# Clearing the second stack of queries early, with single score banks and a fourth bank for the maxima

**Trace summary.** One profiled execution on the slowest core, in us unless ns is written; L12 is line 12 of the kernel. 1 busy time (PEld: TensorE's weight loads), 2 busy tenths in 40 slices (PEclk: granted clock), 3 DMA queues, 4 the chain that ended last, 5 costly groups with the idle time before them and its releaser, 6 DMA issues.

```text
span 926.2 us, 15743 instructions
## 1 busy us (share of the span) xinstructions
PE 819.0 (88%) x4908; PEld 536.8 (58%) x4909; DVE 648.3 (70%) x1378; ACT 471.3 (51%) x781; POOL 537.2 (58%) x609
## 2 busy tenths in 40 slices
PE   4796999479999988998998989899988999899996
PEld 3685765244545544454544534445567878788885
DVE  6685987468898878987886956946534556456545
ACT  3452226255755655655654646565753443466641
POOL 7994222357778775888876977755140524244334
PEclk9998999879999999999999998989999999999999
DMA  6469529915333793432973201131379901233318
GB/s 225 144 190 244 193 86 198 163 57 167 122 115 82 169 182 116 132 108 63 233 177 115 75 35 41 69 102 67 106 242 240 257 22 63 87 104 103 106 41 267
DMA packets 101260, 122.87 MB, mean 133 GB/s; under 512 B 15703, under 2 KB 81818, under 8 KB 99994
## 3 DMA queue, kind: packets, MB, share of 16 engines
q1 hardware_dynamic: 97774, 113.46, 46.0%
q0 software_dynamic: 3408, 8.43, 2.6%
HBM read 57.66 MB, written 61.71 MB: 129 GB/s over the span
## 4 chain that ended last, share of the span: by engine, by line
PE 35%; issue 23%; POOL 21%; DMA 9%; DVE 6%; SPq 4%; ACT 2%; POOLq 0%; DVEq 0%; ACTq 0%
POOL qkp L971 6%; PE mx L1822 3%; PE o L1933 3%; POOL avp L1008 3%; PE st L1917 3%; DMA mraw<-wmoe 3%; POOL avp L990 2%; DMA ain<-sa 2%; PE pg L2024 2%; PE pu L2013 1%; POOL mraw L1029 1%; PE pg L2025 1%; PE pg L2026 1%; SPq L701 1%; SPq L770 1%
## 5 line engine op out<-in xcount | busy, mean ns | idle before, releaser
L1437 DVE TENSOR_REDUCE mxp<-mx 128x1 f32<-128x512 f32 (+1 forms) x468 | 287.9, 661 | 97.1 <-PE mx L1822 78.1
L1233 ACT ACTIVATE pt<-st 128x1024 f32<-128x1024 f32 (+3 forms) x320 | 274.2, 894 | 158.6 <-PE st L1917 90.0
L1822 PE MATMUL mx<-ks,qs 128*128 128x512 f32 (+3 forms) x640 | 228.0, 409 | 9.9 <-DVE mxp L1437 7.1
L1917 PE MATMUL st<-qs,ks 128*128 128x512 f32 (+3 forms) x640 | 197.4, 394 | 40.4 <-ACT pt L1233 34.1
L1822 PEld LDWEIGHTS mx<-ks,qs 128*128 128x128 f32 x640 | 114.3, 192 | 137.8 <-DVE mxp L1437 83.8
L1917 PEld LDWEIGHTS st<-qs,ks 128*128 128x128 f32 x640 | 113.9, 196 | 76.4 <-ACT pt L1233 37.5
L1933 PE MATMUL o<-pt,v 128*17 128x512 f32 (+3 forms) x1280 | 151.6, 546 | 0.0
L990 POOL TENSOR_TENSOR avp<-aexp,ain 128x256 f32<-128x256 f32 (+1 forms) x64 | 79.9, 1281 | 91.7 <-ACT aexp L1264 91.7
L971 POOL TENSOR_TENSOR qkp<-ain 128x256 f32<-128x256 f32 (+1 forms) x64 | 97.5, 1557 | 15.0 <-DMA ain<-sa 15.0
L1008 POOL TENSOR_TENSOR avp<-avp 128x128 f32<-128x128 f32 (+2 forms) x144 | 92.9, 675 | 0.0
L1096 POOL DMA_INDIRECT yrows<-xin,rows x39 | 38.3, 983 | 70.2 <-ACT xin L1316 70.2
(11 more groups left out here) (250 smaller groups left out, 1575.4 us busy)
## 6 DMA issues: line engine op xcount, KB each, us to landing
hrows<-pad SPq DMA_DIRECT2D x17, 1032.0 KB, 8.9
mraw<-wmoe SPq DMA_DIRECT2D x17, 384.0 KB, 4.2
wsp<-mhi SPq DMA_DIRECT2D x17, 384.0 KB, 6.5
wsp<-mraw SPq DMA_DIRECT2D x17, 384.0 KB, 6.6
ain<-sa SPq DMA_DIRECT2D x16, 384.0 KB, 3.1
rows<-hrows SPq DMA_DIRECT2D x39, 129.0 KB, 2.1
qs<-sq SPq DMA_DIRECT2D x18, 256.0 KB
ks<-sq SPq DMA_DIRECT2D x18, 256.0 KB
```

Of the source, the lines that this page charges most:

```text
L1233: act.activation(pt[:, s % 2, pr, :, off:CH], st[pr][:, :, off:CH], ACT.Exp).then_inc(exped, 1)
L1437: dve.tensor_reduce(mxp[:, u % 2, r, pairs[0]:pairs[-1] + 1, e, k0 // CH], bank[:, 0:w * len(pairs)].rearrange("p (s k) -> p s k", k=w), A ...
L1822: last = pe.matmul(bank[:, n * w:(n + 1) * w], qs[g % 2][:, pair, e, q0:q0 + P], ks[g % 2][:, pair, k0:k0 + w], start=n == 0, stop=not dia ...
L1917: last = pe.matmul(st[pr][:, e, off:CH], ks[g % 2][:, pr, kb * P:(kb + 1) * P], qs[g % 2][:, pr, e, c * CH + off:(c + 1) * CH], start=True ...
```

**Timings so far.**

| | before |
|---|---|
| time, median of 3 runs | 923.96 us (922.7 to 924.9) |
| the profiled execution | 927.97 us, span 926.2 us |
| TensorE busy in the span | 819.0 us (88%) |
| VectorE busy | 648.3 us (70%) |
| ScalarE busy | 471.3 us (51%) |
| GpSimd busy | 537.2 us (58%) |
| maxima out of `mx` (L1437) | 468 times, 287.9 us busy |
| exponentials (L1233) | 320 times, 274.2 us busy |
| score products (L1917) | 640 times, 197.4 us busy |
| value products (L1933) | 1280 times, 151.6 us busy |

**Task.**

```python
xn = layernorm(x)                                  # x: 1 x 2048 x 256, fp32
# A: at each token, 16 heads attend to each other (16 x 16 logits, heads above masked)
q, k, v = xn @ Wq.T, xn @ Wk.T, xn @ Wv.T          # (1, 2048, 16, 16)
A = softmax(where(causal_heads, einsum('blhd,blgd->blhg', q, k), -inf))
y = x + einsum('blhg,blgd->blhd', A, v)
# B: causal attention over the 2048 tokens, 16 heads of 16, with bias and rotary positions
h = rms(xn) * w_ln1
q, k, v = rope(h @ wq + bq), rope(h @ wk + bk), h @ wv + bv
s = einsum('bqhd,bkhd->bhqk', q, k) / 4, causal
x1 = xn + (softmax(s) @ v) @ wo
# C: a router picks 2 of 8 experts for each token, and one shared expert runs beside them
h2 = rms(x1) * w_ln2
out = y + x1 + routed(h2) + sigmoid(h2 @ w_sh_eg) * shared(h2)
```

**Modification.** The six DMAs that write zeros into the second stack are taken out; GpSimd clears it in eight memsets between the additions of value tiles 4 to 11. For this the buffers of the projection stage are laid in another order, the store of `xn` goes out at value tiles 0 to 3, and the loads of the stack's queries (six of its twelve parts) go out at value tiles 12 to 14. The copy of the rows of ones in `ks` and the six key parts stay where they were. The pieces of maxima are given out over five places of a step instead of three; `mx` has four banks instead of three; the scores have three banks of one head instead of four in two pairs, and each head has its own exponential.

```diff
-GAPS, LEAD = 3, 6
+NMX = 4
+GAPS, LEAD = 5, 6
...
-    share = [0.36, 0.28, 0.36]
+    share = [0.2] * GAPS
...
+CLEAR_FROM = 4
...
-        mx = [ps(f"mx{i}", [P, CH], F32, p2) for i in range(3)]
-        st = [ps(f"st{i}", [P, 2, CH], F32, p2) for i in range(2)]
+        mx = [ps(f"mx{i}", [P, CH], F32, p2) for i in range(NMX)]
+        st = [ps(f"st{i}", [P, CH], F32, p2) for i in range(3)]
...
                 elif kind == "va" and n % 2:
                     t = n // 2
...
-                    if t in (1, 3, 5, 7):
-                        xn_out(t // 2)
+                    if t < NCH:
+                        xn_out(t)
...
+                    if t == CLEAR_FROM + 8:
+                        sp.wait_ge(q_zero[1], 1)
+                    if CLEAR_FROM + 8 <= t < CLEAR_FROM + 11:
+                        for part in range(2):
+                            stack_part(1, 2 * (t - CLEAR_FROM - 8) + part, slice(0, T), stk_in[1])
...
-            zeros = zb[:, :].bitcast(F32)
-            for e, rows in ((0, slice(KROWS, P)), (1, slice(0, KROWS)), (1, slice(2 * KROWS, P))):
-                n = rows.stop - rows.start
-                for pair in range(2):
-                    sp.dma_start(qs[1][rows, pair, e, :].bitcast(F32).rearrange("p (a n) -> p a n", n=CH // 2),
-                                 zeros[rows, :].unsqueeze(1).broadcast_to([n, 2 * T // CH, CH // 2])).then_inc(q_zero[1], 16)
-            sp.dma_start(ks[1][2 * KROWS:P, :, :].bitcast(F32), ks[0][2 * KROWS:P, :, :].bitcast(F32)).then_inc(k_ones[1], 16)
-            load_stack(1, slice(0, T), stk_in[1])
-            sp.wait_ge(q_zero[1], 16 * 6)
-            sp.wait_ge(k_ones[1], 16)
+            sp.dma_start(ks[1][2 * KROWS:P, :, :].bitcast(F32), ks[0][2 * KROWS:P, :, :].bitcast(F32)).then_inc(stk_in[1], 16)
+            for part in range(STACK_PARTS // 2, STACK_PARTS):
+                stack_part(1, part, slice(0, T), stk_in[1])
...
+            def clear_stack(part):
...
+                n = (part + 4) % 8
+                ins = pool.memset(qs[1][:, n // 4, n // 2 % 2, n % 2 * T // 2:(n % 2 + 1) * T // 2].bitcast(F32), 0.0)
...
             for t in range(NT):
+                if CLEAR_FROM <= t < CLEAR_FROM + 8:
+                    clear_stack(t - CLEAR_FROM)
...
             def exp_pair(s, pr):
                 off = first_key_column(s)
-                act.wait_ge(st_ready, 2 * s + pr + 1)
-                if s >= 2:
-                    act.wait_ge(av_done, s - 1)
-                act.activation(pt[:, s % 2, pr, :, off:CH], st[pr][:, :, off:CH], ACT.Exp).then_inc(exped, 1)
+                for e in range(2):
+                    n = 4 * s + 2 * pr + e
+                    act.wait_ge(st_ready, n + 1)
+                    if s >= 2:
+                        act.wait_ge(av_done, s - 1)
+                    act.activation(pt[:, s % 2, pr, e, off:CH], st[n % 3][:, off:CH], ACT.Exp).then_inc(exped, 1)
...
-            def scores(s, pr):
+            def score(s, pr, e):
                 u, kb = STEPS[s]
                 g, c = UNITS[u]
                 off = first_key_column(s)
-                if s >= 1:
-                    pe.wait_ge(exped, 2 * s + pr - 1)
+                n = 4 * s + 2 * pr + e
+                if n >= 3:
+                    pe.wait_ge(exped, n - 2)
                 diagonal = kb * P >= c * CH
-                for e in range(2):
-                    last = pe.matmul(st[pr][:, e, off:CH], ks[g % 2][:, pr, kb * P:(kb + 1) * P],
-                                     qs[g % 2][:, pr, e, c * CH + off:(c + 1) * CH], start=True, stop=not diagonal)
+                last = pe.matmul(st[n % 3][:, off:CH], ks[g % 2][:, pr, kb * P:(kb + 1) * P],
+                                 qs[g % 2][:, pr, e, c * CH + off:(c + 1) * CH], start=True, stop=not diagonal)
...
             for s in range(NS + 2):
                 if s < NS - 1:
                     before_scores(s + 1)
-                    scores(s + 1, 0)
-                bank_uses(s, 0)
-                if s < NS - 1:
-                    scores(s + 1, 1)
-                bank_uses(s, 1)
+                for n in range(4):
+                    if s < NS - 1:
+                        score(s + 1, n // 2, n % 2)
+                    bank_uses(s, n)
                 if s < NS:
                     weigh(s)
-                bank_uses(s, 2)
+                bank_uses(s, 4)
```

More of the change, by code:

```diff
@@ L303, in block_program @@
         crot = sb("crot", [P, NT * 48], F32, s1)
+        kast = sb("kast", [P, 2, 2 * D], F32, s1)
+        rt1 = sb("rt1", [P, 3, 2 * D], F32, s1)
+        rt2 = sb("rt2", [P, 2 * D], F32, s1)
+        sth = sb("sth", [P, 2, 4, P], F32R, s1)
+        stl = sb("stl", [P, 2, 4, P], F32R, s1)
         bias = sb("bias", [P, 3 * D], F32, s1)
@@ L308, in block_program @@
         vst, aqst = qksb[:, :, 0:D], qksb[:, :, D:2 * D]
[L309 to L313, removed]
         bst = sb("bst", [P, NT, 6], F32, s1)
@@ L416, in block_program @@
         tp = [ps(f"tp{i}", [P, CH], F32, p1) for i in range(2)]
-        pqk = [ps("pqk0", [P, CH], F32, p1)]
+        pqk, pka = [ps("pqk0", [P, CH], F32, p1)], [ps("pka0", [P, CH], F32, p1)]
         qt = [ps(f"qt{i}", [P, 4, P], F32, p1) for i in range(2)]
         pqk.append(ps("pqk1", [P, CH], F32, p1))
-        pka = [ps(f"pka{i}", [P, CH], F32, p1) for i in range(2)]
-        pva = [pqk[1], pka[0]]
+        pka.append(ps("pka1", [P, CH], F32, p1))
+        pva = [pqk[1], pka[1]]
         p1.close()
         p2 = ExitStack()
-        mx = [ps(f"mx{i}", [P, CH], F32, p2) for i in range(3)]
-        st = [ps(f"st{i}", [P, 2, CH], F32, p2) for i in range(2)]
+        mx = [ps(f"mx{i}", [P, CH], F32, p2) for i in range(NMX)]
+        st = [ps(f"st{i}", [P, CH], F32, p2) for i in range(3)]
         o = ps("o", [P, CH], F32, p2)
@@ L476, in block_program @@
         q_zero = [sem(f"q_zero{i}") for i in range(2)]
-        k_ones = [sem(f"k_ones{i}") for i in range(2)]
+        k_ones = sem("k_ones")
         stk_in = [sem(f"stk_in{i}") for i in range(2)]
@@ L626, in side_bank @@
             if (w, c) in EARLY_BANKED:
-                return mx[BANK_AT["side", EARLY_BANKED.index((w, c))] % 3]
+                return mx[BANK_AT["side", EARLY_BANKED.index((w, c))] % NMX]
             return side[side_use[w, c] % 2]
@@ L725, in _ @@
                         sp.wait_ge(sq_out[par], 32 * FIRST_TILES // 2)
-                    sp.wait_ge(k_ones[0], 1)
+                    sp.wait_ge(k_ones, 1)
                     sp.wait_ge(q_zero[0], 1)
@@ L742, in _ @@
                     t = n // 2
+                    if t == 0:
+                        for par in range(2):
+                            sp.wait_ge(sa_out[par], 16 * (NT // 2))
                     aq_out(t)
-                    if t in (1, 3, 5, 7):
-                        xn_out(t // 2)
+                    if t < NCH:
+                        xn_out(t)
                     if t == 8:
@@ L945, in _ @@
                     factors(2, slice(8, NT), NCH)
+            def clear_stack(part):
+                if part == 0:
+                    pool.wait_ge(q_lo, NT)
+                    for i in range(2):
+                        pool.wait_ge(sq_out[i], 32 * (NT // 2))
+                        pool.wait_ge(sa_out[i], 16 * (NT // 2))
+                if part == 4:
+                    pool.wait_ge(sx_out, 16 * NCH)
+                n = (part + 4) % 8
+                ins = pool.memset(qs[1][:, n // 4, n // 2 % 2, n % 2 * T // 2:(n % 2 + 1) * T // 2].bitcast(F32), 0.0)
+                if part == 7:
+                    ins.then_inc(q_zero[1], 1)
             pool.wait_ge(bias_in, 16)
             for t in range(NT):
+                if CLEAR_FROM <= t < CLEAR_FROM + 8:
+                    clear_stack(t - CLEAR_FROM)
                 pool.wait_ge(e_v, t + 1)
@@ L1177, in neg_rows @@
                     act.wait_ge(nr_in[(u - 2) % 4], 64 * ((u - 2) // 4 + 1))
-                act.activation(nmr[:, u % 2, :], mx[BANK_AT["neg", u] % 3][0:8, :], ACT.Copy).then_inc(nr_ready, 1)
+                act.activation(nmr[:, u % 2, :], mx[BANK_AT["neg", u] % NMX][0:8, :], ACT.Copy).then_inc(nr_ready, 1)
             for kind, n in AHEAD_WORK:
@@ L1340, in _ @@
             dve.memset(pad[:, D + 1:ROW].bitcast(mybir.dt.int32), NOWHERE).then_inc(zb_set, 1)
-            dve.memset(ks[0][96:128, :, :].bitcast(F32), 1.0).then_inc(k_ones[0], 1)
+            dve.memset(ks[0][96:128, :, :].bitcast(F32), 1.0).then_inc(k_ones, 1)
             def statistics(c):
@@ L1426, in take_max @@
                 u, r, pairs, e, k0, w, diagonal = PIECES[i]
-                bank = mx[BANK_AT["piece", i] % 3]
+                bank = mx[BANK_AT["piece", i] % NMX]
                 dve.wait_ge(mx_ready, i + 1)
@@ L1460, in context @@
                     dve.wait_ge(ctx_ready, u)
-                ov = mx[BANK_AT["ctx", u] % 3][:, :].rearrange("p (r j d) -> p r j d", r=CH // P, j=G)
```

(38 more changed lines are left out.)

**Forecast.** The prediction took a hole at the start of attention, engines waiting for expert weights behind a full DMA queue, as the removable limit. Sum: 924 - 16.5 (hole) - 2 (half clock) + 4 (loss) - 4 (gain) = about 905 us, range 890 to 917.

**After the run.** Run time went up by 1.2%.

The changed kernel takes 934.7 us (median; 931.67 to 941.97 in four runs), the kernel before 924.43 us (922.7 to 926.58). The ratio is 1.0125, with a 95% interval of 1.0079 to 1.0171: about 10 us slower. Ahead of it stood 905 us, range 890 to 917.

What follows compares the result with a forecast made beforehand.

Steps and rivals of the forecast that it cites:

- The clearing: Start of attention: without zero writes expert weights land in time; gains the 16.5 us hole and 2 us of half clock.
- the empty stretch of 16.5 us: Start of attention, from 175 us: all compute engines stand still awaiting expert weights; removing it gains 16.5 us.
- 2 us of low clock: Just behind the hole at the start of attention: an estimated 2 us of half clock on TensorE, gained.
- ScalarE's extra work: Exponentials in attention: 173 ns more per pair, about 55 us in 320 pairs, mostly hidden in ScalarE's idle time.
- the rest of attention moves less: Attention after the hole: 4 us lost and an estimated 4 us gained.
- 4 us of loss, in the last units: Last units of attention, few pieces left: ScalarE's extra instructions not fully hidden, 4 us allowed.
- 4 us of gain from the fourth maximum bank and the finer places: Attention: TensorE and VectorE wait less for each other, an estimated 4 us gained.
- three score banks as the way to lose: Attention: TensorE waits 0.173 us twice in each of 160 steps, about 960 us; chance of slower 0.07.

**Why the prediction was wrong.**

**The main cause.** The change was 10 us slower because its new step of attention costs 20 us, twice what the early clearing gives, and most of that comes from taking one of four score banks away: ready value products then stand on TensorE behind a score that has to wait. With the early clearing kept and the step of attention as before, the kernel took 914.3 us, against 924.4 before and 934.7 with the whole change. From that kernel to the changed one, four kernels that differ by one thing each give the parts: pieces in five places instead of three, 922.4 us (+8); one head instead of a pair in each exponential, still four score banks, 923.8 (+1, within the spread of the runs); three score banks instead of four, 942.6 (+19, or 16 if each is set against the kernel before timed beside it); four maximum banks instead of three, which are the whole change, 934.7 (-8, or -3 when set so, with intervals that overlap). The score bank that was taken away is the largest part.

**What three score banks do.** The score of a head may be written when the exponential three heads back has read its bank. The fourth score of a step therefore waits for the first exponential of that same step. In program order the value products of the step before came behind it, though all their exponentials were done. In wide steps, which cover all 512 queries of a unit, pieces of maxima stand between the scores, and the steps are hardly longer: the median of 35 of them is 3.07 us, 3.05 before. At the end of a unit (a block of 512 queries for one group of heads) ScalarE must also copy `o` before the next exponentials, and there is less to fill with: the 15 last diagonal steps, from a unit's last 128 queries to the next unit's first value products, grew from 45.2 us before to 56.8 us, and were 43.3 us with four score banks of one head and three maximum banks. With the early clearing and the old step of attention they were 44.8 us; these 12.0 us are most of the 16.3 us by which the profiled attention, from its first value products to its last, differs between that kernel and the changed one (522.9 and 539.2 us).

With the three banks kept and only the value products moved in order, ahead of the fourth score and of the pieces of maxima behind it, those steps took 43.1 us and the kernel 919.6 instead of 934.7 us. So three banks cost this much through the order on TensorE, and not by themselves. How much of the 15 us came from passing the score and how much from passing those pieces was not separated. The order also let TensorE pay for whatever ScalarE had to do ahead of that exponential: the longest of these steps took 6.09 us, while ScalarE waited 2.0 us for an expert weight; with four score banks it waited 3.2 us at the same place, and the step took 2.77 us. The Trainium skill says, in "TensorE: Matmul & The Clock Gate", section "The mechanism", that matmuls start and end in program order, without reordering; the trace agrees: at the end of one unit the held fourth score is the last of three that started from 604.83 us, and the next unit's value products began behind it, at 606.47 us.

**The clearing: right, with the size too large.** The prediction was that without the zero writes the expert weights land in time, the empty stretch of 16.5 us vanishes with 2 us of low clock behind it, and 18.5 us are gained. The stretch did vanish: TensorE is busy 19.4 of the 20 us from 170 to 190 us, where it was busy 3.5. But the gain in time, with the old step of attention, was 924.4 - 914.3 = 10 us, or 12 by the ratio of 0.987. The term left out a new wait: the query loads, sent among the value tiles, held back the small stores of projected rows, which took 5.25 and 7.32 us instead of 1.78, and ScalarE waited for the last of them for 7.6 us before its first exponential. Attention's first value products came at 147.2 us, against 143.2 before. With those loads behind the value tiles they came at 140.6 us, and the third unit began at 177.5 instead of 184.1 us, 18.1 us ahead of the kernel before, which is close to the 18.5 that the prediction had; the kernel took 929.4 instead of 934.7 us, with intervals that overlap. The Trainium skill's "DMA: Bandwidth & Descriptors", section "Queues, rings and completion order", says that each DMA engine takes the descriptors of a ring in order; the stores' times agree with that, without proving it.

**ScalarE's extra work: wrong term.** The prediction put 173 ns on each of 320 pairs, 55 us, and let it hide behind ScalarE's idle time. The exponentials' busy time grew by 25 us only, from 274.2 to 299.3 us, since exponentials that follow each other overlap: four of 512 columns were busy for 2.06 us in a wide step, two of 1,024 for 1.94. It did hide: one head instead of a pair, with four banks, moved the time only from 922.4 to 923.8 us.

**The failed step: "the rest of attention moves less".** For the new step of attention the prediction set 4 us of loss, in the last units, against 4 us of gain from the fourth maximum bank and the finer places. Its sum had no term for three score banks. The new step cost 20 us: 19 us (16 by the ratios) from the score bank and 8 us from the five places, which the prediction had counted as a help, against 3 to 8 us given back by the fourth maximum bank. The prediction did name three score banks as the way to lose, but as a wait in most steps at 0.173 us of extra ScalarE time. It was above all a wait in few steps, the last of each unit, and came from the order of the instructions.

**What stays open.** Why five places cost 8 us was not tried further; moving pieces also moves everything that comes behind them in the order of TensorE and VectorE. Part of it may lie in TensorE's granted clock: in the profiled executions attention is 10.4 us longer with five places than with three, and 8.5 of that lie in the 20 of 159 steps that ran below full clock in one of the two. Why the clock was lower there is not known. The kernel with the value products ahead of the fourth score took 919.6 us, 5 us more than the one with the old step of attention, but their ranges touch (915.8 to 924.3 and 912.6 to 916.9).

**What to carry to other kernels.**

Before a buffer is taken from a producer, write down for each of its instructions which consumer's result it now waits for, and then look at what stands behind that instruction in program order: here ready work was held behind a score that could not start. A gain in a queue should be checked against the small transfers that share it: loads sent among the value tiles made a store of 1.8 us one of 7 us. And parts that compete for one resource (here eight banks: the fourth maximum bank gave 8 us at most, the score bank that paid for it cost 16 to 19) should be timed one by one.

**What the runs showed that was not expected.**

- Splitting an exponential of 1,024 columns into two of 512 costs far less than the difference of single durations (601 ns twice against 1,021): 0.06 us for a pair in a wide step, where four of 512 took 2.06 us and two of 1,024 took 1.94, because neighbours overlap.
- Runs of the changed kernel spread by 10 us, and follow TensorE's mean granted clock: 931.67 us at 0.967, 933.26 and 936.15 at 0.959, 941.97 at 0.952. Part of the distance between two kernels can lie there, so the medians were compared and not the profiled executions, which were 3.0 us under the median after and 3.5 us above it before.
